# Row tiles three to eight: three column blocks summed side by side instead of one after the other

### Which function is being tuned?

```python
def reference(x, itok, Wc, bc, La, Lb, scale, gate_w, Wf, bf, A, B):
    # cond: x is (8, 256, 1024), Wc is (1024, 1024), rank 16
    h = einsum('bsi,oi->bso', x, Wc) + bc
    h = h + scale[itok] * einsum('bsr,bor->bso', einsum('bsi,bri->bsr', x, La[itok]), Lb[itok])
    # ffn: 8 experts of rank 16, the best two by the gate
    weights, selected = top_k(einsum('bsd,ed->bse', h, gate_w), 2)
    w_full = sum(one_hot(selected, 8) * softmax(weights)[..., None], axis=2)
    lora = einsum('ebsr,eor,bse->bso', einsum('bsd,erd->ebsr', h, A), B, w_full)
    return x + einsum('bsd,od->bso', h, Wf) + bf + 2.0 * lora
```

### What does the change do?

In row tiles three to eight (`q` from 2 to 7) the loop over the column blocks moves inside the loops over contraction tiles and parts: each stationary tile is multiplied with blocks 0, 1 and 2 in turn. The three sums of a row tile are open at the same time, and all three banks must be free before the first matmul; before, block 0 asked for one bank and the others for the rest. The last row tile keeps the old order.

```diff
-            for q in range(2, MT):
+            def row_tile(q):
+
+                pe.wait_ge(s_free, NB * (q - 1))
+                for k in range(KT):
+                    for n, (a, m) in enumerate(PASSES):
+                        for b in range(NB):
+                            ins = pe.matmul(block_sums(q, b), wc_hl[q % 2][:, a, k * P:(k + 1) * P], wf_moving[b][:, m, k, :],
+                                            start=(k == 0 and n == 0), stop=(k == KT - 1 and n == 2))
+                            if k == KT - 1 and n == 2:
+                                ins.then_inc(s_blk, 1)
+
+            for q in range(2, MT - 1):
                 pe.wait_ge(s_clo, q - 1)
-                for b in range(NB):
-                    row_tile_block(q, b)
+                row_tile(q)
+            pe.wait_ge(s_clo, MT - 2)
+            for b in range(NB):
+                row_tile_block(MT - 1, b)
```

### Where does the old version spend its time?

How to read it: one execution, slowest core, us unless ns; L and a number is a source line. 1 busy time by engine, 2 the same in 40 slices (tenths; PEclk the granted TensorE clock), 3 DMA queues, 4 the chain that set the end, 5 groups by cost and what they waited for, 6 DMA issues and landing times.

```text
span 342.1 us, 5161 instructions
## 1 busy us (share of the span) xinstructions
PE 337.5 (99%) x1882; PEld 309.7 (91%) x1882; DVE 228.4 (67%) x571; ACT 98.9 (29%) x228; POOL 95.4 (28%) x98
## 2 busy tenths in 40 slices
PE   8999999999999999999999999999999999999995
PEld 8999999999999998899899899899889889989984
DVE  4998898965975688647655663772782864765542
ACT  5554103042042241334223222323321321322210
POOL 2002603722971952330410230050060051032000
PEclk9999999999999999999999999999999999999999
DMA  7951479274194499241161052044034026013002
GB/s 243 288 212 62 171 275 289 68 304 156 62 229 90 174 346 382 81 149 76 61 187 52 31 154 116 2 149 151 1 129 171 0 87 196 17 61 115 0 33 92
DMA packets 21741, 46.70 MB, mean 137 GB/s; under 512 B 5051, under 2 KB 12475, under 8 KB 21460
## 3 DMA queue, kind: packets, MB, share of 16 engines
q1 hardware_dynamic: 20930, 44.87, 39.0%
q10 hardware_dynamic: 786, 1.50, 1.3%
HBM read 29.10 MB, written 16.64 MB: 134 GB/s over the span
## 4 chain that ended last, share of the span: by engine, by line
PE 99%; DVE 0%; issue 0%; DVEq 0%
PE ps L1103 41%; PE ps L1038 26%; PE ps L1054 14%; PE ps L1029 8%; PE ps L1084 7%; PE ps L1066 2%; PE ps L1010 1%; PE ps L1080 1%; DVE o_sb L943 0%; PE ps L1063 0%; DVE ones L720 0%; DVEq L942 0%
## 5 line engine op out<-in xcount | busy, mean ns | idle before, releaser
L1038 PE MATMUL ps<-wf_hl,wc_hl 128*128 128x456 f32 (+1 forms) x504 | 89.1, 339 | 0.0
L1038 PEld LDWEIGHTS ps<-wf_hl,wc_hl 128*128 128x128 f32 x504 | 82.6, 188 | 6.3
L1054 PEld LDWEIGHTS ps<-g,x 128*128 128x128 f32 x384 | 47.4, 188 | 0.7
L1054 PE MATMUL ps<-g,x 128*128 128x264 f32 x384 | 47.7, 283 | 0.0
L1103 PE MATMUL ps<-back,s 128*128 128x456 f32 x192 | 44.9, 369 | 0.0
L1103 PEld LDWEIGHTS ps<-back,s 128*128 128x128 f32 x192 | 35.5, 188 | 4.7
L501 POOL TENSOR_TENSOR x_raw<-x_raw 128x512 f32<-128x512 f32 x8 | 12.6, 1580 | 95.3 <-DVE x L262 95.3
L737 DVE SCALAR_TENSOR_TENSOR bsum<-wf_hl,bc,bsum 128x456 f32<-128x456 f32 (+1 forms) x48 | 35.5, 786 | 0.5 <-DVE tmp L818 0.2
L1103 PE MATMUL ps<-back,x 128*128 128x456 f32 x144 | 34.5, 374 | 0.0
L259 ACT ACTIVATE s<-x_raw 128x512 fp32r<-128x512 f32 x32 | 18.3, 625 | 45.2 <-POOL x_raw L505 42.7
L262 DVE TENSOR_TENSOR s<-x_raw,s 128x512 fp32r<-128x512 f32 x32 | 26.2, 855 | 7.5 <-ACT s L259 7.3
(11 more groups left out here) (99 smaller groups left out, 444.2 us busy)
## 6 DMA issues: line engine op xcount, KB each, us to landing
x_raw<-xT SPq DMA_DIRECT2D x8, 1024.0 KB, 5.1
back<-t_dram SPq DMA_DIRECT2D x7, 912.0 KB, 10.9
t_dram<-stg SPq DMA_DIRECT2D x2, 2280.0 KB, 7.5
out<-o_sb SPq DMA_DIRECT2D x16, 256.0 KB, 2.1
out<-o_sb SPq DMA_DIRECT2D x16, 228.0 KB, 2.1
wc_raw<-wc SPq DMA_DIRECT2D x6, 512.0 KB, 4.0
c_st<-p_dram SPq DMA_DIRECT2D x42, 72.5 KB, 2.4
wf_raw<-wf SPq DMA_DIRECT2D x5, 580.0 KB, 5.4
```

Source lines behind the costliest of these rows:

```text
L1038: ins = pe.matmul(block_sums(q, b), wc_hl[q % 2][:, a, k * P:(k + 1) * P], wf_moving[b][:, m, k, :], start=(k == 0 and n == 0), stop=(k == ...
L1054: ins = pe.matmul(ps[CONV_BANK[h]][:, 0:CW], x[:, 2 * h + i % 2, a, i // 2, :], g[:, m, i, :], start=(i == 0 and n == 0), stop=False, skip ...
```

### What were the times without the change?

| | before |
|---|---|
| time, median of 3 runs | 344.34 us (344.14 to 344.79) |
| profiled execution, its own time | 344.09 us |
| its span | 342.1 us |
| TensorE matmul busy | 337.5 us (99%), 1882 matmuls |
| TensorE weight loads | 309.7 us (91%), 1882 loads |
| VectorE busy | 228.4 us (67%) |
| ScalarE busy | 98.9 us (29%) |
| GpSimd busy | 95.4 us (28%) |
| granted TensorE clock | 1.00 of full |

### What was expected?

TensorE, busy 99% of the span, was taken to bound the kernel. A late start of 1.05, a wait of 1.2 and about 0.2 for the routing sum to 2.45 us, giving 346.7 us, range 345.3 to 347.9.

### Faster or slower?

Run time went up by 0.53%.

| | before | after |
|---|---|---|
| time, median of 7 runs each | 344.79 us (343.99 to 345.15) | 346.10 us (345.68 to 346.67) |
| ratio of the runs, 95% interval | | 1.0053 (1.0044 to 1.0063) |
| profiled execution, its own time | 344.09 us | 346.23 us |
| its span | 342.1 us | 344.2 us |

By the ratio of the runs the kernel is slower by 0.53%, 1.8 us of 344.8. The two medians of the table differ by 1.3 us; against the median of 21 later executions of the kernel before, 344.35 us, the difference is 1.75 us.

A forecast was written before the change was run, and what follows sets the result against it.

The forecast's parts named there:

- That the order gives TensorE nothing: Row tiles in the changed loop: no matmul or column removed, one row tile takes about 12.75 us whatever its matmul order.
- The late start: Start of row tile three: waits until all three banks of row tile one are read, about 31.3 instead of 30.25, +1.05 us.
- Which tile delays the token stack: VectorE reads tiles three to seven late anyway; tile eight's end, moved to about 107.7, makes t1 2.5 us late.
- How much of it reaches TensorE: Token stack's transpose and after: t1 at about 111.3, TensorE waits about 1.2 us more, plus about 0.2 for the routing.
- The other side: Strongest rival, six row tiles: streams keeping one stationary tile run nearer 2.4 columns per ns, saving about 7 us; faster 0.05.

### Why was the prediction right about the time and wrong in one link?

The change made the kernel 0.53% slower, 346.1 us where 346.7 was forecast. The cause is two losses. TensorE starts the changed loop later, by about 0.9 us over the runs, because the first changed row tile (three) waits for all three banks of row tile one; and 0.9 us are lost, in the profile, at the transposes of the token stack (0.61) and behind the routing (0.26), because row tile six ends all its blocks at once, which pushes VectorE's bias work and folds, and through them the token stack, past the moment at which TensorE needs it. With the old order put back in row tiles three and six alone, and the new one kept in the other four, the kernel takes 344.48 us against 344.35 before (ratio 1.0005, interval 0.9997 to 1.0014).

- **That the order gives TensorE nothing: right.** 176.2 ns for a matmul in the new loop, 176.4 in the old. Each matmul keeps its weight load in the records (432 and 432), and the loads overlap the matmuls: a load's record is 188 ns long while the matmuls come every 176. The Trainium skill (TensorE: Matmul & The Clock Gate, Back-to-back issue gap) says that in a stream of loads and matmuls the spacing is set by both, pipelined; the trace agrees that they overlap. Its formula for an isolated gap, columns divided by 2.4 plus 2.5 ns, would be about 164 ns as an estimate for this loop's mean of 387 columns; the measured 176 decides. The granted clock is 1.00 in both kernels, the 2.4 GHz level.
- **The late start: right, and near its size.** The prediction had row tile three start at 31.3 instead of 30.25, +1.05 us, since the last read of row tile one's banks ended at 31.11. Measured: that read ended at 31.28 and the row tile started at 31.49. TensorE's recorded wait is only 0.51 us, since in that execution the first stage ended later than in the profile before (30.97 by the records, where the old loop had begun at 30.25). In all three profiles with the new order in this tile it started 0.20 to 0.21 us behind the last read of those banks; in the three with the old order it started 0.5 to 1.6 us ahead of that read. Over the runs, putting the old order back in this tile took the ratio from 1.0053 to 1.0026, 0.9 us; where row tile six had the old order already, it took it from 1.0050 to 1.0005, 1.5 us. The two sizes agree within the intervals of the runs.
- **Which tile delays the token stack: wrong.** The prediction said that VectorE reads row tiles three to seven late anyway, with slack, and that row tile eight's late end delays the subtraction t1, on which the token stack hangs. With row tile eight back in the old order nothing was won (ratio 1.0064, interval 1.0037 to 1.0091; t1 80.18 us after the start of row tile three, against 80.27). What holds t1 is a fold of the bias rows ahead of it in VectorE's order. VectorE stood idle for 3.33 us before it could read row tile six (82.47), the bias terms behind that started 2.2 us later (88.49 against 86.29; 0.96 of it beyond the later start of the loop), each fold waits for a DMA made after the one ahead, and that fold started at 109.58 and not at 106.62. With row tile six back as well as three, the fold ran at 107.86 and TensorE's wait was gone. TensorE waited for no bank between row tiles three and nine, so for the banks there was slack; but VectorE's order also carries work for a later stage, and for that the slack didn't suffice.
- **How much of it reaches TensorE: forecast too large.** The prediction put t1 at 111.3, and 1.2 us of waiting at the stack's transpose plus 0.2 for the routing. t1 came at 111.76, but the interval to the transpose grew by 0.61 us only, and to the routing by 0.26 more. A wait of 0.70 us that VectorE had before the first token rows is gone: the delay used it up. That the sum came near the measured time is in part luck: the delay came about as large by another link, and it met a slack that the prediction hadn't counted.
- **The other side, streams at nearly 2.4 columns per ns and 340 us: didn't happen.** The rate stayed at 2.19 columns per ns (six row tiles of 27,840 columns in 76.13 us).

### What carries over to other kernels?

Summing several blocks side by side moves all their ends near the end of the tile, and all bank waits to its start: look at every engine that read the blocks one by one, and follow its queue past the reads to the next stage that TensorE waits for. An in-order engine that gets its input later delays everything behind it, also what has nothing to do with that input; the link that matters may be several stages away. When a change gives every tile of a loop a new order, put it back tile by tile: with two of the six tiles back in the old order, no loss beyond the noise was left here (ratio 1.0005, interval 0.9997 to 1.0014).

### What was not expected of the hardware?

The end of the first stage, which is fed by DMA, differs between executions: in profiles of kernels whose first stage is the same code, row tile three with its old order began at 30.25, 30.57 and 31.01 us. With the new order its start follows VectorE's reading of weights that come by DMA as well, and it began at 31.23, 31.49 and 32.28 us. A difference of 1 us between two single profiles isn't yet the change's; the intervals from the start of row tile three on agree between like kernels within 0.15 us (96.52, 96.58 and 96.67).
